# More warm-up matmuls ahead of the projections, layer-one row maxima turned by 32-column products, and new orders on every engine

**Trace summary.** The page is one execution under the profiler, slowest core; times in us unless marked ns, Lnnn a source line. Parts: engine busy times, 40 slices in busy tenths (PEclk is TensorE's granted clock), DMA queues, the critical chain, the costliest instruction groups (busy, mean ns, idle before and its releaser), DMA issues.

```text
span 117.8 us, 3150 instructions; the slowest of 8 cores (114.8 to 117.8 us)
## 1 busy us (share of the span) xinstructions
PE 108.5 (92%) x1231; PEld 75.6 (64%) x1231; DVE 89.0 (76%) x180; ACT 76.7 (65%) x123; POOL 19.3 (16%) x47
## 2 busy tenths in 40 slices
PE   2499999999969969999999999999999998999990
PEld 0158996556535525645549689888685655999960
DVE  5988699999999838999979958198697577822141
ACT  7662899898938967999999870345561965342120
POOL 7898000000000031000050140700100210100000
PEclk9999999999999999999999999999999999999999
DMA  3999999999999815200000000000000000000002
GB/s 61 190 108 129 143 154 173 166 164 171 178 319 279 315 44 90 49 0 6 6 0 0 6 3 0 0 0 0 6 0 0 0 6 0 0 6 0 0 0 89
DMA packets 4255, 8.42 MB, mean 71 GB/s; under 512 B 657, under 2 KB 2577, under 8 KB 4242
## 3 DMA queue, kind: packets, MB, share of 16 engines
q0 software_dynamic: 1296, 4.26, 24.4%
q1 hardware_dynamic: 2514, 3.50, 9.4%
q10 hardware_dynamic: 432, 0.46, 2.2%
HBM read 12.22 MB, written 0.26 MB: 106 GB/s over the span
## 4 chain that ended last, share of the span: by engine, by line
PE 90%; DVE 2%; DMA 2%; issue 2%; SPq 1%; ACT 0%
PE psum L457 85%; PE psum L551 3%; DMA mrow_row<-in_mrow 2%; DVE mxw L922 1%; SPq L432 1%; PE psum L612 1%; DVE ctx L994 0%; DVE att L1004 0%; PE psum L641 0%; DVE stat L804 0%; PE psum L607 0%; ACT xT L773 0%; DVE mv L806 0%; DVE rstd L808 0%
## 5 line engine op out<-in xcount | busy, mean ns | idle before, releaser
L922 DVE TENSOR_REDUCE mxw<-psum 128x4 f32<-128x1024 f32 x24 | 28.6, 1219 | 3.5 <-PE psum L457 3.5
L752 ACT ACTIVATE P<-psum 128x1024 f32<-128x1024 f32 x24 | 23.8, 1030 | 6.4 <-PE psum L457 6.2
L457 PE MATMUL psum<-masks,table 128*32 128x512 bf16 (+2 forms) x432 | 24.7, 359 | 1.1 <-issue 1.1
L913 DVE TENSOR_SCALAR masks<-idx,tables 128x2048 bf16<-128x2048 bf16 (+2 forms) x27 | 18.2, 697 | 2.5 <-PE psum L457 2.4
L457 PEld LDWEIGHTS psum<-masks,table 128*32 128x32 bf16 x432 | 10.8, 96 | 10.8 <-issue 2.3
L735 ACT ACTIVATE masks<-idx,ramp 128x2048 bf16<-128x2048 bf16 (+2 forms) x9 | 16.6, 1847 | 0.5 <-PE psum L457 0.5
L457 PE MATMUL psum<-P,V 128*32 128x256 f32 x192 | 12.4, 383 | 0.0
L1022 POOL TENSOR_TENSOR rstd<-rstd,mhalf 128x1 f32<-128x1 f32 x8 | 4.8, 598 | 39.5 <-DVE rstd L808 39.5
L777 ACT ACTIVATE idx<-psum,later 128x128 f32<-128x128 f32 x16 | 4.7, 368 | 7.1 <-PE psum L457 7.1
L1066 POOL TENSOR_TENSOR att<-att,kf 128x256 f32<-128x256 f32 x3 | 2.2, 727 | 42.1 <-ACT kf L766 42.1
L787 ACT ACTIVATE th<-psum 128x128 f32<-128x128 f32 (+1 forms) x12 | 3.3, 276 | 7.8 <-PE psum L457 7.1
(11 more groups left out here) (146 smaller groups left out, 187.6 us busy)
## 6 DMA issues: line engine op xcount, KB each, us to landing
idx<-in_indices POOLq DMA_DIRECT2D x6, 512.0 KB, 14.2
w<-in_L_ffn_w SPq DMA_DIRECT2D x2, 1024.0 KB, 12.4
idx<-in_indices POOLq DMA_DIRECT2D x2, 352.0 KB, 14.0
V<-in_v SPq DMA_DIRECT2D x1, 512.0 KB, 15.0
idx<-in_indices POOLq DMA_DIRECT2D x1, 384.0 KB, 5.2
later<-in_later SPq DMA_DIRECT2D x1, 324.5 KB, 8.1
xin<-in_x SPq DMA_DIRECT2D x2, 128.0 KB, 3.2
ctx<-in_ctx ACTq DMA_DIRECT2D x2, 128.0 KB, 4.2
```

Of the source, the lines that this page charges most:

```text
L457: return nc.tensor.matmul(o, l, r, start=start, stop=stop, skip_group_check=True)
L752: nc.scalar.activation(to, score_banks(name, b, k).rearrange("p j n -> p (j n)"), ACT.Exp, scale=L.scale).then_inc(probs_ready[i][b], 1)
L913: nc.vector.tensor_scalar(to, index, entry[:, k:k + 1], None, ALU.is_equal).then_inc(index_masks_ready["dve"], 1)
L922: nc.vector.tensor_reduce(to, score_banks(name, b, k).rearrange("p j (s t) -> p j s t", s=HALVES), AX.X, ALU.max, negate=True).then_inc(ma ...
```

**Starting point.**

| what | value |
|---|---|
| time, median of 3 runs | 121.66 us (121.29 to 122.97) |
| profiled execution, its own time | 119.63 us |
| its span, slowest core (core 5) | 117.8 us, the cores from 114.8 to 117.8 |
| busy: TensorE / VectorE / ScalarE / GpSimd | 108.5 / 89.0 / 76.7 / 19.3 us |

**Computes.**

```python
x = x + tanh(g_xattn[0]) * L0_xattn(layernorm(x), ctx, mask, mask, Wq, bq, Wk, bk, Wv, bv)   # 16 heads of 8, masked softmax
x = x + tanh(g_ffn[0])   * L0_ffn(layernorm(x), w_r, b_r, w1, b1, w2, b2)                     # router keeps half of the rows, gelu
x = x + tanh(g_xattn[1]) * L1_xattn(layernorm(x), ctx, ctx, gamma)                            # 8 heads of 16, no projections
x = x + tanh(g_ffn[1])   * L1_ffn(layernorm(x), lut, gate_idx, up_idx, down_idx)              # weights are lut[idx], 16 entries
```

**Change tried.** Four things. (1) TensorE's list opens with 18 warm steps ahead of the mask row's product, where it had 2, and has 7 more behind it, ahead of the first projection. (2) A turn of layer one (turn0) is made of eight products with 32 columns of weights each, in place of two transposes; turn1 keeps its transposes. (3) The lists of all engines but the DMA issuer's are in a new order, with other banks: among other things projk.1.0 follows projk.0.0, the zero fill zeros.0.2 and keys.0.1 and keys.0.2 come later on ScalarE, and VectorE takes over mask.6.3. (4) The step y waits for the three key tiles of the second attention (keys_ready), since x2 takes the place of ctx0, which they read.

```diff
@@ ORDER, the beginnings of the lists @@
-        warm.68.0@0 warm.77.0@1 mrow.0.0@2 projk.0.0@6 projq.0.0@7 val0.0.0@6 projq.1.0@3 warm.62.0@4 selk0.0.0@2 selq0.0.0@5 projk.1.0@1 selq0.0.1@0
-        selk0.0.1@7 warm.33.0@4 max0.0.0@2 max0.0.1@0 selq0.1.0@5 warm.38.0@4 selk0.1.0@7 selq0.1.1@2 selk0.1.1@5 turn0.0.0@0 val0.1.0@4 max0.0.2@2
...
+        warm.0.0@3 warm.1.0@3 warm.2.0@3 warm.4.0@3 warm.5.0@3 warm.7.0@3 warm.8.0@3 warm.9.0@3 warm.10.0@3 warm.11.0@3 warm.69.0@0 warm.65.0@7
+        warm.36.0@1 warm.67.0@0 warm.46.0@7 warm.59.0@4 warm.24.0@7 warm.53.0@4 mrow.0.0@1 warm.12.0@3 warm.13.0@3 warm.14.0@3 warm.16.0@3 warm.17.0@3
+        warm.18.0@3 warm.15.0@6 projk.0.0@6 projk.1.0@3 projq.0.0@6 val0.0.0@1 selk0.0.0@2 projq.1.0@6 warm.6.0@0 selq0.0.0@1 selq0.0.1@7 selk0.0.1@2
+        max0.0.0@4 max0.0.1@0 selk0.1.0@3 val0.1.0@6 selk0.1.1@2 selq0.1.0@7 max0.0.2@4 turn0.0.0@1 lut.0.0@2 lut.0.1 lut.0.2 lut.0.3 max0.0.3@6
...
-        zeros.0.0 ctx.0.0 first.0.0 ctx.1.0 zeros.0.1 mtake.0.0 zeros.0.2 khigh.0.0 qhigh.0.0 qhigh.1.0 evk0.0.0 evq0.0.0 evq0.0.1 khigh.1.0 evk0.0.1
+        zeros.0.0 ctx.0.0 first.0.0 ctx.1.0 zeros.0.1 mtake.0.0 khigh.0.0 khigh.1.0 qhigh.0.0 value0.0.0 evk0.0.0 qhigh.1.0 evq0.0.0 evq0.0.1 evk0.0.1
...
-        blank.0.0 cols.0.0 stats.0.0 stats.1.0 scale.0.0 place.0.0 scale.1.0 ktake.0.0 maskrows.0.0 krest.0.0 qrest.0.0 table.0.0 qrest.1.0 ktake.1.0
+        blank.0.0 cols.0.0 stats.0.0 stats.1.0 scale.0.0 place.0.0 ktake.0.0 maskrows.0.0 ktake.1.0 krest.0.0 scale.1.0 krest.1.0 qrest.0.0 table.0.0
...
@@ turn0 and turn1 @@
                     pe.wait_ge(ident_set, 2)
                     pe.wait_ge(maxima_ready[i][b], 2 * k + 2)
                     for s in range(HALVES):
-                        last = nc.tensor.transpose(o[:, 128 * s:128 * s + 128], mxw[i][:, (NB * b + k) if i else k, s, :], ident[:, :])
+                        if i == 1:
+                            last = nc.tensor.transpose(o[:, 128 * s:128 * s + 128], mxw[1][:, NB * b + k, s, :], ident[:, :])
+                            continue
+                        for j in range(4):
+                            last = mm(o[32 * j:32 * j + 32, 128 * s:128 * s + 128], mxw[0][:, k, s, 32 * j:32 * j + 32], ident[:, :])
@@ y @@
                     dve.wait_ge(mlp0_ready, b + 1)
                     dve.wait_ge(bias_kept, b + 1)
+                    dve.wait_ge(keys_ready, 3)
                     nc.vector.scalar_tensor_tensor(out=x2[:, b, :], in0=bank("down0", b, 0)[:, 0:T], scalar=tgs[:, b:b + 1], in1=yb[:, b, :],
                                                    op0=ALU.mult, op1=ALU.add).then_inc(mlp0_added, 1)
```

More of the change, by code:

```diff
@@ L127 @@
     "pe": """
-        warm.68.0@0 warm.77.0@1 mrow.0.0@2 projk.0.0@6 projq.0.0@7 val0.0.0@6 projq.1.0@3 warm.62.0@4 selk0.0.0@2 selq0.0.0@5 projk.1.0@1 selq0.0.1@0
-        selk0.0.1@7 warm.33.0@4 max0.0.0@2 max0.0.1@0 selq0.1.0@5 warm.38.0@4 selk0.1.0@7 selq0.1.1@2 selk0.1.1@5 turn0.0.0@0 val0.1.0@4 max0.0.2@2
-        max0.0.3@6 lut.0.0@1 lut.0.1 lut.0.2 exp0.0.0@4 exp0.0.1@6 max0.0.4@2 lut.0.3 turn0.0.1@5 lut.1.0@0 max0.0.5@2 exp0.0.2@4 max0.0.6@6 lut.1.1
-        lut.1.2 lut.1.3 lut.2.0@1 lut.2.1 max0.0.7@4 max0.1.0@6 exp0.0.3@2 lut.2.2 lut.2.3 turn0.0.2@0 turn0.0.3@5 pv0.0.0@4 exp0.0.4@0 max0.1.1@6
@@ L132 @@
[L132 to L139, removed]
@@ L140 @@
-        turn1.1.1@2 den1.0.0@6 exp1.1.2@2 exp1.1.3@4 pv1.1.0@0 pv1.1.1 warm.60.0@5 turnx3.0.0@4 up1.0.0@2 up1.0.1@4 up1.0.2@7 up1.0.3@3 up1.0.4@2
-        down1.0.0@6 turnx3.1.0@1 down1.0.1 up1.0.5@3 up1.1.0@1 up1.1.1@0 down1.0.2 down1.0.3 up1.1.2@1 down1.1.0@2 down1.0.4 down1.1.1 down1.1.2
-        up1.1.3@5 up1.1.4@4 up1.1.5@0 down1.1.3 down1.0.5 down1.1.4 down1.1.5""",
-    "act": """
-        zeros.0.0 ctx.0.0 first.0.0 ctx.1.0 zeros.0.1 mtake.0.0 zeros.0.2 khigh.0.0 qhigh.0.0 qhigh.1.0 evk0.0.0 evq0.0.0 evq0.0.1 khigh.1.0 evk0.0.1
[L145 to L150, removed]
@@ L151 @@
-    "dve": """
-        blank.0.0 cols.0.0 stats.0.0 stats.1.0 scale.0.0 place.0.0 scale.1.0 ktake.0.0 maskrows.0.0 krest.0.0 qrest.0.0 table.0.0 qrest.1.0 ktake.1.0
[L153 to L160, removed]
@@ new lines @@
+        exp0.0.0@4 selq0.1.1@1 max0.0.4@2 lut.1.0@0 max0.0.5@6 turn0.0.1@1 lut.1.1 exp0.0.1@2 exp0.0.2@4 lut.1.2 lut.1.3 turn0.0.2@3 lut.2.0@1
+        max0.0.6@4 exp0.0.3@6 max0.1.0@2 lut.2.1 lut.2.2 lut.2.3 lut.3.0@5 pv0.0.0@4 max0.0.7@0 exp0.0.4@6 max0.1.1@2 lut.3.1 pv0.0.1 turn0.0.3@0
+        lut.3.2 exp0.0.5@2 exp0.0.6@0 max0.1.2@6 lut.3.3 turn0.1.0@3 pv0.0.2 max0.1.3@0 max0.1.4@2 exp0.0.7@6 lut.4.0@5 lut.4.1 exp0.1.0@6 max0.1.5@0
+        pv0.0.3 lut.4.2 turn0.1.1@3 lut.4.3 max0.1.6@0 exp0.1.1@6 den0.0.0@3 max0.1.7@4 exp0.1.2@0 lut.5.0@2 turn0.1.2@6 lut.5.1 lut.5.2 turn0.1.3@4
@@ new lines @@
+        lut.5.3 lut.6.0@7 exp0.1.3@4 exp0.1.4@0 lut.6.1 pv0.1.0@6 pv0.1.1 exp0.1.5@4 exp0.1.6@2 exp0.1.7@0 lut.6.2 lut.6.3 lut.7.0@4 pv0.1.2 lut.7.1
+        pv0.1.3 lut.7.2 lut.7.3 lut.8.0@0 turnx1.0.0@3 den0.1.0@2 up0.0.0@1 up0.0.1 up0.0.2 up0.0.3 up0.0.4@7 rank.0.0@3 up0.0.5 up0.0.6 lut.8.1
+        lut.8.2 lut.8.3 down0.0.0@5 up0.0.7 down0.0.1 down0.0.2 turnx1.1.0@1 down0.0.3 down0.0.4 down0.0.5 down0.0.6 down0.0.7 up0.1.0@4 up0.1.1
+        up0.1.2 up0.1.3 rank.1.0@6 up0.1.4@0 up0.1.5 up0.1.6 down0.1.0@1 down0.1.1 max1.0.0@2 max1.0.1@4 max1.0.2@6 up0.1.7 down0.1.2 down0.1.3
@@ new lines @@
+        down0.1.4 down0.1.5 turn1.0.0@0 down0.1.6 down0.1.7 max1.0.3@2 exp1.0.0@6 exp1.0.1@0 warm.37.0@4 warm.3.0@4 warm.76.0@4 turn1.0.1@2
+        warm.61.0@3 max1.1.0@4 max1.1.1@6 exp1.0.2@2 exp1.0.3@0 pv1.0.0@5 max1.1.2@2 max1.1.3@6 turn1.1.0@1 pv1.0.1 exp1.1.0@2 exp1.1.1@0 turn1.1.1@7
+        den1.0.0@5 exp1.1.2@6 exp1.1.3@2 pv1.1.0@0 pv1.1.1 warm.78.0@1 turnx3.0.0@7 up1.0.0@6 up1.0.1@4 up1.0.2@5 up1.0.3@0 down1.0.0@7 up1.0.4@1
+        turnx3.1.0@5 down1.0.1 down1.0.2 up1.0.5@3 down1.0.3 up1.1.0@0 down1.0.4 down1.0.5 up1.1.1@3 up1.1.2@6 up1.1.3@4 up1.1.4@1 down1.1.0@6
@@ new lines @@
+        down1.1.1 up1.1.5@0 down1.1.2 down1.1.3 down1.1.4 down1.1.5""",
+    "act": """
+        zeros.0.0 ctx.0.0 first.0.0 ctx.1.0 zeros.0.1 mtake.0.0 khigh.0.0 khigh.1.0 qhigh.0.0 value0.0.0 evk0.0.0 qhigh.1.0 evq0.0.0 evq0.0.1 evk0.0.1
+        mask.0.3 evk0.1.1 evq0.1.0 evk0.1.0 value0.1.0 place.0.0 exp0.0.0 evq0.1.1 mask.1.3 exp0.0.1 exp0.0.2 mask.2.3 exp0.0.3 place.1.0 place.2.0
+        exp0.0.4 mask.3.3 exp0.0.5 exp0.0.6 place.3.0 exp0.0.7 mask.4.3 exp0.1.0 take0.0.0 take0.0.1 place.4.0 exp0.1.1 mask.5.3 exp0.1.2 place.5.0
+        exp0.1.3 exp0.1.4 keys.0.0 gates.0.0 exp0.1.5 exp0.1.6 exp0.1.7 mask.7.3 take0.1.0 take0.1.1 place.6.0 takex1.0.0 mask.8.3 gelu.0.0 place.7.0
+        gelu.0.1 zeros.0.2 gelu.0.2 gelu.0.3 gelu.0.4 gelu.0.5 gelu.0.6 keys.0.1 takex1.1.0 gelu.0.7 keys.0.2 place.8.0 gelu.1.0 gelu.1.1 gelu.1.2
+        gelu.1.3 gelu.1.4 gelu.1.5 gelu.1.6 gelu.1.7 exp1.0.0 exp1.0.1 exp1.0.2 exp1.0.3 take1.0.0 take1.0.1 exp1.1.0 exp1.1.1 exp1.1.2 exp1.1.3
+        takex3.0.0 tanh.0.0 tanh.0.1 tanh.0.2 tanh.0.3 tanh.0.4 takex3.1.0 tanh.0.5 tanh.1.0 tanh.1.1 tanh.1.2 tanh.1.3 tanh.1.4 tanh.1.5""",
@@ new lines @@
+    "dve": """
+        blank.0.0 cols.0.0 stats.0.0 stats.1.0 scale.0.0 place.0.0 ktake.0.0 maskrows.0.0 ktake.1.0 krest.0.0 scale.1.0 krest.1.0 qrest.0.0 table.0.0
+        qrest.1.0 mask.0.0 max0.0.0 max0.0.1 mask.0.1 mask.0.2 add0.0.0 max0.0.2 mask.1.0 mask.1.1 max0.0.3 mask.1.2 max0.0.4 add0.0.1 max0.0.5
+        mask.2.0 mask.2.1 mask.2.2 add0.0.2 mask.3.0 max0.0.6 mask.3.1 max0.1.0 mask.3.2 max0.0.7 max0.1.1 add0.0.3 mask.4.0 max0.1.2 add0.1.0
+        mask.4.1 mask.4.2 max0.1.3 max0.1.4 max0.1.5 mask.5.0 add0.1.1 mask.5.1 max0.1.6 mask.5.2 max0.1.7 add0.1.2 mask.6.0 add0.1.3 mask.6.1
+        divide0.0.0 mask.6.2 mask.6.3 mask.7.0 maskany.0.0 mask.7.1 divide0.0.1 mask.7.2 stats.0.1 mask.8.0 scale.0.1 router.0.0 mask.8.1 divide0.1.0
+        mask.8.2 divide0.1.1 stats.1.1 router.0.1 scale.1.1 router.1.0 y.0.0 stats.0.2 router.1.1 scale.0.2 max1.0.0 max1.0.1 max1.0.2 add1.0.0 y.1.0
+        stats.1.2 max1.0.3 scale.1.2 add1.0.1 max1.1.0 max1.1.1 max1.1.2 add1.1.0 max1.1.3 add1.1.1 divide1.0.0 divide1.0.1 stats.0.3 scale.0.3
+        divide1.1.0 divide1.1.1 stats.1.3 silu.0.0 silu.0.1 scale.1.3 silu.0.2 silu.0.3 silu.0.4 silu.0.5 silu.1.0 last.0.0 silu.1.1 silu.1.2 silu.1.3
+        silu.1.4 silu.1.5 last.1.0""",
@@ L161 @@
     "pool": """
-        ident.0.0 clear.0.0 swap.0.0 idx.0.0 pow.0.0 pow.1.0 idx.1.0 ones.0.0 widen.0.0 idx.2.0 idx.3.0 idx.4.0 idx.5.0 idx.6.0 idx.7.0 join0.0.0
-        idx.8.0 pow.0.1 join0.1.0 pow.1.1 bias.0.0 pow.0.2 widen.0.1 bias.1.0 pow.1.2 join1.0.0 pow.0.3 pow.1.3""",
+        ident.0.0 clear.0.0 idx.0.0 pow.0.0 pow.1.0 idx.1.0 idx.2.0 swap.0.0 widen.0.0 idx.3.0 idx.4.0 ones.0.0 idx.5.0 idx.6.0 idx.7.0 idx.8.0
+        join0.0.0 pow.0.1 join0.1.0 pow.1.1 bias.0.0 widen.0.1 pow.0.2 bias.1.0 pow.1.2 join1.0.0 pow.0.3 pow.1.3""",
```

**Outcome.** Slower: a run takes 1.7% more time than it did.

| | before | after |
|---|---|---|
| time, median of 20 runs each | 120.89 us | 122.65 us (121.02 to 125.19) |
| ratio after to before | | 1.0171, 95% interval 1.0118 to 1.0223 |
| profiled execution, its own time | 119.63 us | 124.21 us |
| its span, slowest core | 117.8 us | 122.5 us (the cores from 117.5 to 122.5) |
| median span of a core, over 25 and 20 runs | 116.4 us | 118.8 us |

What follows compares the result with a forecast made beforehand. Bounds: slow TensorE and the wait for key and query strips to 15 us, TensorE and VectorE alternately to 45, then full TensorE. Start -1.5, turns +0.6, order -0.6 gave -1.5 us: 120.2 us, range 118.0 to 122.4.

Steps and rivals of the forecast that it cites:

- the start: Up to about 15 us, TensorE slow and all waiting for key and query strips: a faster clock and moved zero fill, -1.5 us.
- the turns: Layer one's eight turns as float32 products: near 1.2 us more, half landing in TensorE's idle time, so +0.6 us.
- the order: VectorE idles 2.4 us between 30 and 45 us; a new interleaving may save 0.6 us of it.
- The durations show two levels, and the warm-ups fill the gap: TensorE's start: 1.2 GHz until some 12.5 us, then 2.4; eighteen warm-ups fill its idle 1.9 to 4.5 us.
- The mask row's 2.07 us become about 1.1: Mask row's product on TensorE, behind the warm-ups: at the higher clock level 2.07 us become about 1.1; projections and selections halve.
- the strongest way to a slower kernel: Warm-ups don't lift the clock before projections: mask row 2 us late, projections another 1.5, costlier turns, 124.5 us; slower given 0.15.
- 1.2 us of VectorE's idle time and 0.3 us of a zero fill reach the end: Between 8 and 14 us, TensorE alone would give back 2.5 to 3 us; only VectorE's idle 1.2, perhaps 0.3 more, count.
- About 0.5 us a turn: Layer one's turn as sixteen instructions: products at 0.03 us each, about 0.5 us, where two transposes took 0.38 us.
- Near 1.2 us over eight turns, half of it in idle time: Layer one's turns: 0.1 to 0.2 us more each; half lands in TensorE's 1.95 us idle between 30 and 45 us.
- A new interleaving may save 0.6 us: Between 30 and 45 us: the new order saves 0.6 of VectorE's 2.4 us of idle time.

**Why the prediction was wrong.**

The kernel was forecast to become 1.5 us faster (120.2 us, at most 122.4) and measured 122.65 us, slower by 1.7% (1.2% to 2.2%).

The main cause is the new turn of the row maxima: sixteen instructions in place of two, 112 products and as many weight loads more, between 18 and 50 us, where the DMA engines are full until some 42 us (DMA share 0.97 to 1.04 between 20 and 40 us). It costs TensorE time, and it makes TensorE reach the end of a 16 KB block of instructions before the next one is there, so that it stops ("gap") until the block has landed. With the transposes put back alone the median span of a core fell from 118.8 to 116.85 us, against 116.35 us of the kernel before, timed beside it, and the gaps of TensorE from 2.88 to 1.30 us. The new turn alone, in the old kernel, raised the median span from 116.35 to 118.4 us.

That is shown for the typical core. For the slowest core, by which the kernel is timed, it is shown in part. With the transposes back alone, four of five executions still took 120.3 to 123.9 us. With the loads of the later weights moved behind the indices and the new turn kept, the ratio was 1.003 (0.993 to 1.013) in place of 1.017, though the median span of a core (117.8 us) was still 1.65 us above that of the kernel before, and with the transposes back as well 0.993 (0.985 to 1.002). The late loads weren't tried alone in the old kernel, so their own gain isn't parted from the turn's loss.

Three terms of the sum missed: the start by 1.25 us (-1.5 forecast, -0.25 measured at the first reduction of maxima), the turns by 1.4 us (+0.6 forecast, +2.0 measured), and the order by its 0.6 us.

- **"The durations show two levels, and the warm-ups fill the gap": right.** The selection products of the keys' rest part (kl), 0.63 us at 11.3 us on core 5 before, take 0.40 us at 9.6 us on core 0 after. But core 5 was one of the late ones: the durations halved at 9.9 to 12.9 us on the eight cores of before, and on core 0 of before the same products took 0.40 us at 10.2 us already.
- **"The mask row's 2.07 us become about 1.1": right on five cores of eight, missed on three.** It took 1.12 us on core 0 and 2.07 us on cores 1 and 7. That was the strongest way to a slower kernel as it was named (the clock doesn't rise before the projections, and the added warm-ups delay them; 124.5 us). It came true on single cores: their mask row started 1.1 us late, the seven warm-ups took 1.5 us, and their first reduction came 1.5 to 1.9 us behind the median of before. How much of the slowest core's time that is wasn't parted: with the warm-ups cut back the ratio was 1.012 (0.998 to 1.025). The 124.5 us don't follow from its terms, which are 3.5 us and the turns above 121.66 us.
- **"1.2 us of VectorE's idle time and 0.3 us of a zero fill reach the end": missed.** The first reduction of maxima starts 0.25 us earlier in the median (14.05 against 14.3 us), because the mask row starts 1.1 us later in the median behind 18 warm-ups and seven more follow it, so that the projections start 0.8 us later on the five cores and 2.6 us later on the three. With the warm-ups cut back to two ahead and none behind, the median span of a core went from 118.8 to 118.4 us.
- **"About 0.5 us a turn": right in size.** Measured 0.44 to 0.57 us. **"Near 1.2 us over eight turns, half of it in idle time": this is the step that failed.** The sum priced sixteen instructions by their time in the array and not by their delivery, and took 0.6 us to reach the end; the typical core paid 1.95 to 2.05 us. The time in the array was about as forecast: the new turn alone in the old kernel raised the twelve turns of both layers from 3.38 to 4.89 us, in the changed kernel they take 4.66 us, and with transposes there 4.04. The gaps beside them grew by 0.6 us in the old kernel and by 1.6 us in the changed one. The 1.95 us of idle time that was to take in half of the cost was itself two such gaps, 0.89 and 1.07 us of "issue" that end at 34.9 and 43.1 us on core 5 of before, at products 319 and 442. It was read as slack; it was a limit.
- **"A new interleaving may save 0.6 us": missed.** The new orders alone, with transposes and two warm-ups, gave a median span of 117.45 us against 116.35, and a ratio of 1.011 (0.990 to 1.032): no gain, and a loss isn't shown. Why the gaps are longer in this order with no more instructions (1.72 against 0.89 us) stays open. One candidate wasn't tried: the new order asks for the ninth chunk of indices, 384 KB, at 13 us in place of 42, and so puts it into the stretch with full DMA engines.

Account of the typical core, +2.4 us: gaps +2.0 (2.88 - 0.89), turns +1.3 (4.66 - 3.38, of which 0.7 comes with the new places of the transposes), start -0.25, together 3.05, and -0.65 not traced to a step. Gaps, turns and start are read from the one profiled execution of each kernel, and their median cores lie 3.6 us apart (115.7 and 119.3 us); against these the same terms leave +0.55 us.

(The Trainium skill, "Runtime: NRT & Kernel Launch", section "Instruction fetch mechanics", has the refill in blocks of 256 instructions; the gaps 120 to 123 products apart agree with it. Its "mostly hidden" holds for the crossings behind 50 us in the changed kernel, none of which has a gap of over 0.3 us, and not for those beside full DMA engines.)

**What to carry to other kernels.**

Where the DMA engines are full, count TensorE's instructions as well as its time: an edit that swaps two instructions for sixteen can cost gaps beside its time in the array. Before idle time is counted as slack, see what ends it. An "issue" gap that stands in the middle of a group without a wait, at the same product number on every core and beside a packet of the instruction queue, is a late block of instructions; fewer instructions or transfers moved out of that stretch can shorten it, and the same transfers put elsewhere can open a gap there. For a time that is the slowest core's, look at the cores one by one: an edit that helps five and hurts three can lose.

**What the runs showed of the hardware.**

- TensorE went on 0.9 to 1.7 us after the end of a 16 KB instruction packet, in 99 of 99 gaps.
- Eighteen warm-ups from 1.25 us on raised the clock by 6 us on 23 of 32 cores (four kernels with them); on nine it rose only at 10 us or later, with the same work up to then. What told the cores apart the traces don't show.
- After gaps of 1.4 to 2.4 us the clock fell for 3.4 us on some cores and not on others: on core 0 of the changed kernel after 2.00 us, not on core 2 after 1.65 us, and in the old kernel with 32-column turns on one core after 2.36 us and on another not after 2.35 us.
- Two float32 transposes of 128x128 hold TensorE for 0.22 to 0.37 us to the next start, depending on the neighbours; the same turn in sixteen 32-column instructions for 0.44 to 0.57 us.
- With DMA share near 1.0 the next 16 KB of instructions landed 5.5 to 7.6 us after TensorE had passed product 324, with 3 MB of loads moved away 2.7 to 4.5 us after.
